# Which DMA queue issues the stores of a pairwise bilinear kernel

## The diff under test

ScalarE issues the stores of pairs 8 to 113, each right after it has waited for its own two bias additions. SyncE skips these pairs' waits and stores, and keeps the loads, the stores of pairs 0 to 7, and those of the tail but the last, which was ScalarE's before.

```diff
+HEAD_STORES = HEAD        # 8
+def scalar_stores(n):
+    return HEAD_STORES <= n < TAIL      # TAIL is 114
 ...
 @block.sync
             for u, (n, halves, _) in enumerate(UNITS):
                 if halves.start == 0:
                     load(due for due in LOADS if due[0] == n + LOAD_LEAD)
+                if scalar_stores(n):
+                    continue
                 sp.wait_ge(biased, u + 1)
                 store(u)
 ...
 @block.scalar
+            def store(u):
+                n, halves, rows = ALL_UNITS[u]
+                slot = u % RESULT_SLOTS
+                act.dma_start(out[OUT_INDEX[n], :, halves, rows], result[:, slot, halves, rows]
+                              ).then_inc(stored[slot], 16)
 ...
                 added.then_inc(biased, 1)
+                if scalar_stores(n):
+                    act.wait_ge(biased, u + 1)
+                    store(u)
 ...
-            n, halves, rows = CHUNKS[-1]
             act.wait_ge(last_chunk_biased, 1)
-            act.dma_start(out[OUT_INDEX[n], :, halves, rows], result[:, CHUNK_SLOTS[-1], halves, rows]
-                          ).then_inc(stored[CHUNK_SLOTS[-1]], 16)
+            store(len(ALL_UNITS) - 1)
```

## What the kernel has to compute

```python
# emb_inputs (4096, 16, 256), weight (120, 256, 256), bias (120, 256), all float32
row_idx, col_idx = np.triu_indices(16, k=1)
p = emb_inputs[:, row_idx]
q = emb_inputs[:, col_idx]
out = jnp.einsum('bpe,pef->bpf', p, weight) * q + bias
```

## The kernel as it stood

| | before |
|---|---|
| time, median of 3 runs | 341.03 us |
| profiled execution, its own time | 340.33 us |
| its span, slowest core (all: 337.7 to 338.8) | 338.8 us |
| PE (TensorE matmul) busy | 332.1 us, 98% |
| DVE (VectorE) busy | 212.1 us, 63% |
| ACT (ScalarE) busy | 167.3 us, 49% |
| POOL (GpSimd) busy | 148.5 us, 44% |
| HBM read, written by the core | 39.97 MB, 62.91 MB |

### Profiler output for the unedited kernel

How to read it: one execution, slowest core, us unless ns; L and a number is a source line. 1 busy time by engine, 2 the same in 40 slices (tenths; PEclk the granted TensorE clock), 3 DMA queues, 4 the chain that set the end, 5 groups by cost and what they waited for, 6 DMA issues and landing times.

```text
span 338.8 us, 4704 instructions; the slowest of 8 cores (337.7 to 338.8 us)
## 1 busy us (share of the span) xinstructions
PE 332.1 (98%) x1471; PEld 273.8 (81%) x1471; DVE 212.1 (63%) x226; ACT 167.3 (49%) x251; POOL 148.5 (44%) x64
## 2 busy tenths in 40 slices
PE   7999999999999999999999999999999999999995
PEld 4788888888888888888888888888888888888884
DVE  2978766566555555556565555558776776668643
ACT  3276454544444555544444555444445554544554
POOL 0145445444453525344453535345444645365510
PEclk9999999999999999999999999999999999999998
DMA  7999999999999999999999999999999989989565
GB/s 169 307 320 341 304 357 312 354 290 369 296 355 298 358 313 341 341 310 342 307 335 325 338 325 337 341 277 297 275 284 284 301 301 287 285 275 310 206 248 173
DMA packets 30408, 103.19 MB, mean 305 GB/s; under 512 B 3376, under 2 KB 4144, under 8 KB 30384
## 3 DMA queue, kind: packets, MB, share of 16 engines
q1 hardware_dynamic: 29952, 102.57, 94.7%
q10 hardware_dynamic: 432, 0.33, 0.5%
HBM read 39.97 MB, written 62.91 MB: 304 GB/s over the span
## 4 chain that ended last, share of the span: by engine, by line
PE 96%; DMA 2%; DVE 1%; issue 0%; ACTq 0%; DVEq 0%
PE xw L316 96%; DMA w_raw<-w_first 2%; DVE w_lo L229 0%; DVE w_hi L223 0%; ACTq L383 0%; DVE x_lo L234 0%; DVE result L288 0%; DVE result L293 0%; DVEq L226 0%; DVEq L292 0%; DVEq L291 0%; DVEq L287 0%; DVEq L286 0%; DVEq L217 0%
## 5 line engine op out<-in xcount | busy, mean ns | idle before, releaser
L400 ACT ACTIVATE result<-result,bias_sb 128x512 f32<-128x512 f32 x239 | 160.8, 719 | 158.7 <-DVE result L265 155.7
L302 POOL TENSOR_TENSOR w_lo<-w_raw,w_hi 128x1024 fp32r<-128x1024 f32 (+1 forms) x60 | 148.3, 2472 | 174.2 <-DVE w_hi L223 174.2
L265 DVE TENSOR_TENSOR result<-xw,x_raw 128x1024 f32<-128x1024 f32 (+1 forms) x125 | 147.1, 1177 | 114.9 <-PE xw L316 113.4
L316 PE MATMUL xw<-x_hi,w_hi 128*128 128x512 f32 (+1 forms) x484 | 184.9, 388 | 1.3 <-ACT x_hi L390 1.3
L316 PE MATMUL xw<-x_hi,w_lo 128*128 128x512 f32 (+1 forms) x484 | 184.9, 388 | 0.4 <-DVE w_lo L229 0.4
L316 PE MATMUL xw<-x_lo,w_hi 128*128 128x512 f32 (+1 forms) x484 | 184.9, 388 | 0.0
L316 PEld LDWEIGHTS xw<-x_hi,w_hi 128*128 128x128 f32 x484 | 90.7, 188 | 20.4 <-issue 2.1
L316 PEld LDWEIGHTS xw<-x_hi,w_lo 128*128 128x128 f32 x484 | 90.9, 188 | 19.5 <-issue 0.8
L316 PEld LDWEIGHTS xw<-x_lo,w_hi 128*128 128x128 f32 x484 | 90.8, 188 | 18.8
L223 DVE CAST w_hi<-w_raw 128x1024 fp32r<-128x1024 f32 (+2 forms) x65 | 42.4, 652 | 6.1 <-DMA w_raw<-w_first 6.1
L247 DVE TENSOR_TENSOR x_lo<-x_raw,x_hi 128x1024 fp32r<-128x1024 f32 x14 | 17.8, 1270 | 1.4 <-ACT x_hi L378 1.3
(11 more groups left out here) (5 smaller groups left out, 0.6 us busy)
## 6 DMA issues: line engine op xcount, KB each, us to landing
out<-result SPq DMA_DIRECT2D x114, 512.0 KB, 11.6
w_raw<-weight SPq DMA_DIRECT2D x56, 512.0 KB, 12.4
x_raw<-x SPq DMA_DIRECT2D x15, 512.0 KB, 12.9
out<-result SPq DMA_DIRECT2D x11, 256.0 KB, 2.7
w_raw<-w_head SPq DMA_DIRECT2D x7, 256.0 KB, 9.0
x_raw<-x_first SPq DMA_DIRECT2D x2, 256.0 KB, 4.8
w_raw<-w_first ACTq DMA_DIRECT2D x2, 128.0 KB, 4.9
out<-result SPq DMA_DIRECT2D x1, 128.0 KB, 2.9
```

Of the source, the lines that this page charges most:

```text
L265: nc.vector.tensor_tensor(result[:, u % RESULT_SLOTS, halves, rows], xw[:, u % PSUM_SLOTS, halves, rows], x_raw[:, j, halves, rows], ALU.m ...
L302: nc.gpsimd.tensor_tensor(w_lo[:, split, k], w_raw[:, raw, k], w_hi[:, split, k].bitcast(F32), ALU.subtract).then_inc(w_split, 1)
L316: done = nc.tensor.matmul(xw[:, u % PSUM_SLOTS, half, rows], w[:, n % WEIGHT_SLOTS, k, f], xs[:, row, k, rows], start=start and t == 0, st ...
L400: added = nc.scalar.activation(result[:, u % RESULT_SLOTS, half, rows], result[:, u % RESULT_SLOTS, half, rows], ACT_IDENTITY, bias=bias_s ...
```

## Forecast, written ahead of the run

The prediction took TensorE to bound the kernel where the change acts, so 341.0 us plus a gain of 0 made 341 us. It predicted 341.1 us, 340.0 to 344.3 us in 8 of 10 cases.

## Measured

Run time went up by 2.5%.

The changed kernel took 350.22 us (median of 5 runs) against 341.14 us (5 runs, 340.77 to 342.69 us). One of its runs was disturbed, at 362.93 us; without it they took 349.02 to 350.83 us, and the ratio is 1.025, 95% interval 1.0226 to 1.0277. The forecast was 341.1 us with a range up to 344.3 us, so it missed. The profiled execution took 350.83 us; its slowest core, core 2, has a span of 349.2 us (cores 344.1 to 349.2).

What follows compares the result with a forecast made beforehand.

Steps and rivals of the forecast that it cites:

- TensorE bounds, and no gain can come from moving stores: From 80 to 200 us TensorE is busy throughout, no wait for a store or load on its path: gain 0.
- ScalarE has room for an issue: Per pair of 2.70 us, ScalarE is busy 1.31 us, leaving 1.39 us for one store issue, so it keeps up.
- In two lines the loads should pass the waiting stores: In the DMA queues, where store and load both take 13 us in one line, loads would overtake stores in two.
- loads get earlier, which nothing uses: Loads would land earlier after the change, with no use for it, so 0 us gained.
- a margin for the stores alone: At VectorE's reuse of result slots, 3 us of margin left where there were 8.6, with four PSUM slots behind.
- The waiting goes over to the stores, which then land in 18.6 us and still come in time: With 3.6 MB of stores in flight, stores take 18.6 us to land, within the 21.7 us of a result slot.
- The estimate left 0.6 MB for the loads: Of 4.2 MB in flight at 324 GB/s, 0.6 MB were loads and 3.6 MB stores.
- The margin of a result slot: VectorE reuses a slot after 24.3 us, less multiply and bias 21.7 us; margin 8.6 us before the change, 3 after.
- Slower if two lines lower the DMA rate by 4% and result slots come back late: Until 200 us; stores land 7 us later, TensorE stalls 3 to 4 us: 344.5 us; slower by over 0.5%, chance 0.18.

## Looking back

### Why the prediction was wrong

The change moved the stores of pairs 8 to 113 to ScalarE's queue, and the forecast was that the time stays the same; it rose by 2.5% (349.02 to 350.83 us against 340.77 to 342.69 us, ratio 1.0226 to 1.0277).

The main cause of the slowdown: when ScalarE's queue opened at pair 8, SyncE's queue still held about 13 us of transfers ahead of the next weight load, stores among them, and a few us later the new queue had half of the 16 DMA engines (from 40 to 56 us 2.47 MB each). While the load waited, 3.59 MB of later stores went out beside it. It took 28.5 us to land on the slowest core (23.5 to 27.5 us on the others) instead of 13.9 to 14.9. TensorE waited 9.7 us for it once, and the clock that had dropped cost 1.4 us more; together that is about the 10.4 us by which the slowest core's span grew. With the stores of pairs 0 to 7 put on ScalarE's queue too, so that no store stood ahead of a load, the kernel took 340.5 us, as before the change (ratio 0.9993, 0.9976 to 1.0011).

- "TensorE bounds, and no gain can come from moving stores": right for the gain, but that no wait for a load stands on TensorE's path held only as long as the loads landed in time. No variant was measurably faster than the kernel before; the one with all stores moved took the same time.
- "ScalarE has room for an issue": right. Issuing a store takes it 0.34 to 0.36 us, which its busy time leaves out (38.92 us of 80 against 38.82), and with the stores of all pairs up to 113, 114 of them, on it the time was unchanged.
- "In two lines the loads should pass the waiting stores", and "loads get earlier, which nothing uses": this step failed. It looked at the steady state of two lines and put the hand-over at nothing. The waiting stores were in the loads' own line, and the new stores passed the loads. The margin that mattered was the loads': this load may take about 19 us to land before TensorE waits (28.5 us less the wait of 9.7; 18.8 to 19.8 us over the eight cores), and before the change it took 13.9 to 14.9. An estimate from the trace shows that it had to miss that: some 4.7 us at the full rate until the new queue moved, then the other 9.2 of 13.9 us at half the rate, make 23 us. The prediction worked out a margin for the stores alone.
- "The waiting goes over to the stores, which then land in 18.6 us and still come in time": not what the change did (stores landed in 9.1 us from 120 to 200 us, since the hole had emptied the lines), but it is what happened with all stores moved: 18.6 us from 60 to 120 us, 17.6 us from 120 to 200 us, and no wait of TensorE. That the number fits is in part luck. The estimate left 0.6 MB for the loads, but in that run loads took 10.0 us to land, and 1.92 MB moved in their line while one of them waited for 13.1 us. (The margin of a result slot before the change, 21.7 less 13.0 us, is 8.7 us and not 8.6.)
- "Slower if two lines lower the DMA rate by 4% and result slots come back late": the right side for the wrong reason. No row gave the 4%. The rate from 120 to 200 us was 323 GB/s against 324, and no multiply waited for a store.
- Two other readings of the slowdown were tried. Keeping SyncE paced by every pair's bias, so that it couldn't run ahead, still gave 349.6 us and a load of 26.8 us. Making the switch at pair 40 gave 346.9 us with the wait near 140 us in place of 60, and none on the two cores whose line had been the shortest (13.1 and 14.4 us, against 16.8 us where the wait was longest); at pair 84, where transfers land in 7 us, it gave 341.2 us and no wait. So the cause is how much waits in the line when the second opens, and neither the head, nor SyncE's pace, nor two queues as such.

The Trainium skill, page "DMA: Bandwidth & Descriptors", section "Queues, rings and completion order", says that each engine takes its queue rows in turn, a packet at a time. The trace agrees as far as it shows this: between 40 and 56 us the changed kernel moved 679 of the profile's packets for one queue and 674 for the other, but what one turn takes isn't seen. The same page, section "Issuing engines are not separate DMA queues", says that DMAs of all issuing engines share the 16 DMA engines, which fits the unchanged 323 GB/s.

What stays open: why the load was later on some cores than on others. From its issue to its landing its own line moved 4.65 MB on the core where it took 23.5 us and 5.33 MB where it took 28.5 us. Why the line before a switch differs from core to core (13.1 to 16.8 us with the switch at pair 40) wasn't followed either.

### What to carry to other kernels

When the DMA engines are full and one queue holds many microseconds of work (13 us here), moving some transfers to a second queue doesn't only reorder them: what is left in the first queue went on at half the pace here until it had run down. Before moving, multiply the present landing time of the urgent transfers by two, which was about the worst seen here (13.9 to 14.9 us became 23.5 to 28.5 us), and hold it against the time within which they must land. If the split is wanted, make it from the first store on (here that cost nothing), or where transfers land quickly (at 7 us it cost 0.3%).

### What the runs showed of the hardware that was not expected

The share between two full queues was even to under 1% of the packets (679 and 674), though one queue had just opened and the other held older transfers. A new queue starts late when the engines are full: ScalarE's first packets moved 3.6 to 3.9 us after its first store was issued on the eight cores of the changed kernel, and 3.4 to 4.3 us with the switch at pair 40 or at the start; at pair 84, where transfers landed in 7 us, it was 1.0 to 2.7 us, and for the kernel's last store before the change 0.8 to 0.9 us. The trace has 16 increments of a semaphore for each of these transfers, and the landing times here are those of the last. For the load that took 28.5 us the first came after 15.6 us, for a load of 13.9 us before the change after 8.3 us, and for the one of 23.5 us with the switch at pair 40 after 5.1 us. A queue of 13 us of waiting work lasts: before the change it stood at 13 us from 60 to 200 us without TensorE noticing, while a single wait of 9.7 us brought the landings down to 8 to 10 us from 80 to 200 us.
